# One-pass projection of restacked halves, 18 lookup fields, and squares summed by rows of 16, in a recommendation kernel on one core

## What was changed

Samples are now projected in half steps of 128.

- 18 fields are looked up (9 pairs of tables, three of them with 1250 rows), 21 are gathered: 42 gathers a step.
- Ids of the lookup fields are loaded once, cast by ACT, stored to DRAM as float16, and broadcast from there in two parts a step (`load_ids`). DVE compares four fields at a time, 1024 wide (two fields in the last group), in two parts of a group; two buffers instead of three.
- A unit is four elements of a half (six units, the last has two). PE writes its transposes into every fourth (second) column of PSUM, so that samples are outside and elements inside. ACT rounds, DVE subtracts, as before.
- New: for each j the 39 rows of the high half are copied by DMA to rows 0 to 38 (`stack_top`, by ACT) and to rows 39 to 77 (`stack_high`, by SP) of a buffer xs, the 39 rows of the low half to rows 78 to 116 (`stack_low`, by SP). One weight ws holds low weight, high weight, high weight in the same rows. One matmul of 512 columns replaces three of 256.
- ACT squares 1024 columns into a buffer with 16 numbers a sample, DVE reduces each group of 16 (`add_up`), and four such sums a half step into z.
- Dense features are loaded and split a step at a time. A step has 32 units of the timetable (L), and steps 2 to 5 are the loop. The ring for gather descriptors is set to 8192.

```diff
-PAIR_CH = [8] * 6 + [10]
+PAIR_CH = [8] * 6 + [10] * 3
+GROUPS = [(0, 1), (2, 3), (4, 5), (6, 7), (8,)]
...
+UNIT_AT = [QUADS * h + 3 * u for h in range(2) for u in range(UNITS)]
+TURN_AT = [at - 6 for at in UNIT_AT]
...
+HOT_AT = [(-9.5, -8.5), (-0.5, 0.7), (4, 5), (9.5, 10.5), (15.5, 16.5)]
...
+                def stack_high(s, h, u):
+                    sp.wait_ge(xh_ready, at_units(s) + UNITS * h + u + 1)
+                    sp.nop(nofuse=True)
+                    wait_projected(sp, s, h, u - XS)
+                    w = TB * WIDTH[u]
+                    for j in range(ROWS_J[u]):
+                        sp.dma_start(xs[u % XS][F:2 * F, j, 0:w].bitcast(F32), xh[u % 2][j:KT:J, 0:w].bitcast(F32)).then_inc(stacked[u % XS], 16)
...
+                sp.wait_ge(hot, NG)
+                load_ids(1, 1)
+                sp.dma_start(w1z[:, :], w1[0:P, :]).then_inc(rest_in, 16)
...
+                        if not first:
+                            pool.wait_ge(turned_up, at_units(s - 2) + UNITS * (h + 1))
...
-                            mm = pe.transpose(turned[u % 2][0:KT, g, h, :], x[2 * p + h][:, e0:e0 + EG * (KT - 1) + 1:EG],
-                                              ident[:, :])
+                    o = turned[u % 2][0:KT, 0:TB * WIDTH[u]].rearrange("p (b g) -> p b g", g=WIDTH[u])
+                    for g in range(WIDTH[u]):
+                        e0 = UG * u + g
+                        mm = pe.transpose(o[:, :, g], x[k][:, e0:e0 + EG * (KT - 1) + 1:EG], ident[:, :])
...
-                        pe.matmul(o, wjh[j][:, :], xh[:, u % XR, g, :], start=True, stop=False)
-                        pe.matmul(o, wjh[j][:, :], xl[:, u % XR, g, :], start=False, stop=False)
-                        mm = pe.matmul(o, wjl[j][:, :], xh[:, u % XR, g, :], start=False, stop=True)
...
+                    if n % 3 == 0:
+                        wait_stacked(pe, s, h, u)
+                    if n % 2 == 0:
+                        wait(pe, squared, (s * 2 + h) * SQUARES + n // 2 - 1)
+                    o = delta[n // 2 % 2][:, n % 2, :, :]
+                    if n < QUADS - 1:
+                        mm = pe.matmul(o.rearrange("p b g -> p (b g)"), ws[:, :], xs[u % XS][:, n % 3, :], start=True, stop=True)
...
+                    for j in range(ROWS_J[u]):
+                        act.dma_start(xs[u % XS][0:F, j, 0:w].bitcast(F32), xh[u % 2][j:KT:J, 0:w].bitcast(F32)).then_inc(stacked[u % XS], 16)
...
+                    to = sq[m // 2 % 2][:, :, 8 * (m % 2):8 * (m % 2) + 8].rearrange("p b (q g) -> p q b g", g=UG)
+                    act.activation(to, delta[m % 2][:, :, :, :], ACT.Square).then_inc(squared, 1)
...
+                    for c in range(part * ch // 2, (part + 1) * ch // 2):
+                        ins = dve.tensor_scalar(hot_of[g][:, c, :, :], idh[:, 2 * pairs[0]:2 * pairs[-1] + 2, :],
...
-                    dve.tensor_tensor(acc[p][:, :], acc[p][:, :], sq[(quad - 1) % SQ][:, :], ALU.add).then_inc(summed, 1)
...
+                    dve.tensor_reduce(zp[:, :, r], sq[r % 2], AX.X, ALU.add).then_inc(summed, 1)
+                    if r == SUMS - 1:
+                        dve.wait_ge(summed, (s * 2 + h) * SUMS + SUMS)
+                        dve.tensor_reduce(z[p][:, h * TB:(h + 1) * TB], zp[:, :, :], AX.X, ALU.add).then_inc(z_ready, 1)
```

More of the change, by code:

```diff
@@ L41 @@
 WIDE = (slice(0, 112), slice(112, KP))
-PAIR_CH = [8] * 6 + [10]
+PAIR_CH = [8] * 6 + [10] * 3
 PAIRS = len(PAIR_CH)
 N_ONEHOT = 2 * PAIRS
-MAX_CH = max(PAIR_CH)
 PARTS = 3
+GROUPS = [(0, 1), (2, 3), (4, 5), (6, 7), (8,)]
+NG = len(GROUPS)
+GROUP_OF = {k: g for g, pairs in enumerate(GROUPS) for k in pairs}
+IDS_PARTS = (slice(0, 12), slice(12, N_ONEHOT))
+IDS_LAST_GROUP = (2, NG - 1)
+GATHERS = F - N_ONEHOT
 J = 3
@@ L89 @@
 READ_LAG = -0.2
-HOT_LEAD = 2.7
-HOT_AT = [at - HOT_LEAD for kind, what, at in JOBS if kind == "look" and what[1] == 0]
-CAST_AT = max(HOT_AT) + 1
+HOT_AT = [(-9.5, -8.5), (-0.5, 0.7), (4, 5), (9.5, 10.5), (15.5, 16.5)]
+IDS_AT = (6, 17.5)
+LOOKS = 2 * PAIRS
+MLP_READS = [2, 4, 6, 7]
+MLPS = MLP_READS[-1]
 def mlp_jobs(s):
@@ L98, in mlp_jobs, with build @@
         if kind == "mlp":
-            yield n, max(at, EG - 0.6) if part >= 2 and isinstance(s, int) and s == STEPS - 1 else at
-def last_in_ring(n, ring, slot):
-    return max(m for m in range(n) if m % ring == slot)
+            yield n, at - 20 if isinstance(s, int) and s == STEPS - 1 else at
 def timetable(rows, s):
-    steps = [(at + k * EG, k, name, n) for k in (-1, 0, 1) for at, name, n in rows(s + k)
-             if START <= at + k * EG < START + EG]
+    steps = [(at + k * L, k, name, n) for k in (-1, 0, 1) for at, name, n in rows(s + k)
+             if START <= at + k * L < START + L]
     return [step[1:] for step in sorted(steps, key=lambda step: step[0])]
-LOOKS = 2 * PAIRS
-MLP_READS = [2, 4, 6, 7]
-MLPS = MLP_READS[-1]
-def build(nc, tables, ids, ids_by_field, dense_t, w_t, w1, b1, w2, b2, w3, out):
+def build(nc, tables, ids, ids_by_field, ids16, dense_t, w_t, w1, b1, w2, b2, w3, out):
     with ExitStack() as ctx:
@@ L163, in build @@
-        dense_f = acc_all[0:D, :, :].rearrange("p k c -> p (k c)")
-        y = [sb(f"y{k}", [1, NB], F32) for k in range(2)]
+        dense_f = sb("dense_f", [P, NB], F32)
+        dense = sb("dense", [P, NB], F32R)
+        y = sb("y", [1, NB], F32)
         w1z = sb("w1z", [P, H1], F32)
@@ L288, in _, with rows @@
[L288 to L292, removed]
+                    sp.dma_start(b1s[:, :], b1.rearrange("(k p) -> p k", p=P)).then_inc(bias_in, 16)
+                    sp.dma_start(b2s[:, :], b2.rearrange("(k p) -> p k", p=P)).then_inc(bias_in, 16)
+                def rows(s):
+                    todo = []
+                    if in_range(s):
+                        todo += [(at + STACK_HIGH_LAG, "stack high", U) for U, at in enumerate(TURN_AT)]
+                        todo += [(at + STACK_LOW_LAG, "stack low", U) for U, at in enumerate(TURN_AT)]
+                    if in_range(s, last=STEPS - 3):
+                        todo += [(QUADS * h - 5, "idx", h) for h in range(2)]
+                        todo += [(IDS_AT[part], "ids", part) for part in range(2)]
+                    if in_range(s, first=1, last=STEPS):
+                        todo += [(-6.4, "dense", 0)]
+                    return todo
@@ L498, in rows @@
                     if in_range(s):
-                        todo += [(TURN_AT[u] + HIGH_LAG, "high half", u) for u in range(UNITS)]
-                        todo += [(QUAD_AT[q] + SQUARE_LAG, "square", q) for q in range(QUADS)]
+                        todo += [(at + HIGH_LAG, "high half", U) for U, at in enumerate(TURN_AT)]
+                        todo += [(at + STACK_TOP_LAG, "stack top", U) for U, at in enumerate(TURN_AT)]
+                        todo += [(2 * m + 1.3, "square", m) for m in range(2 * SQUARES)]
                     if in_range(s, first=1, last=STEPS):
                         todo += [(at + JOB_LAG + READ_LAG, "read mlp", n) for n, at in mlp_jobs(s)]
-                    if in_range(s, last=STEPS - 2):
-                        todo += [(CAST_AT + 0.1 * half, "cast ids", half) for half in range(2)]
+                        todo += [(-5.2, "dense", 0)]
                     return todo
```

470 lines of the change are left out of this document (257 added, 213 removed).

## The computation

```python
e = jnp.stack([tbl_0[ids[:, 0]], ..., tbl_38[ids[:, 38]]], axis=1)      # b f e
delta = jnp.einsum('uf,bfe->bue', inner_w, e)
z = jnp.sum(delta * delta, axis=-1)
h = jnp.concatenate([z, dense_ctx], axis=1)                              # 128 + 16
h = jnp.maximum(h @ W_top1 + b_top1, 0.0)                                # 512
h = jnp.maximum(h @ W_top2 + b_top2, 0.0)                                # 256
y = h @ W_top3
```

## Baseline

| | us |
|---|---|
| device time, median of 3 runs | 967.73 |
| lowest, highest run | 964.75, 969.58 |
| span of the profiled execution | 600.5 |
| median less span | 367.2 |
| PE, DVE, ACT, POOL busy in the span | 493.2, 434.2, 256.5, 418.1 |

### One profiled run, no edit

One profiled execution on the slowest core, in us unless ns is written; L12 is line 12 of the kernel. 1 busy time (PEld: TensorE's weight loads), 2 busy tenths in 40 slices (PEclk: granted clock), 3 DMA queues, 4 the chain that ended last, 5 costly groups with the idle time before them and its releaser, 6 DMA issues.

```text
span 600.5 us, 11038 instructions
## 1 busy us (share of the span) xinstructions
PE 493.2 (82%) x4000; PEld 472.8 (79%) x4000; DVE 434.2 (72%) x821; ACT 256.5 (43%) x314; POOL 418.1 (70%) x407
## 2 busy tenths in 40 slices
PE   0045489994999699998999599987999539999997
PEld 0035489894999689988999599987999539999995
DVE  4159959984878668775888579774888519787782
ACT  1175334361545244353536244352535214455763
POOL 6777677777777777777777777777777777772000
PEclk9998789996999879997999889996999859999999
DMA  3783765211631166113731177113531851110000
GB/s 69 141 199 97 98 124 103 38 25 45 92 64 23 24 77 98 27 26 50 90 61 25 24 79 95 24 27 46 93 62 30 84 82 25 25 25 10 2 2 0
DMA packets 35560, 35.00 MB, mean 58 GB/s; under 512 B 10816, under 2 KB 27203, under 8 KB 35497
## 3 DMA queue, kind: packets, MB, share of 16 engines
q1 hardware_dynamic: 22696, 21.18, 23.2%
q0 software_dynamic: 12800, 13.13, 12.0%
q10 hardware_dynamic: 16, 0.01, 0.0%
HBM read 34.28 MB, written 0.01 MB: 57 GB/s over the span
## 4 chain that ended last, share of the span: by engine, by line
POOL 50%; PE 18%; issue 17%; DVE 5%; DMA 4%; SPq 3%; ACT 1%; POOLq 0%
POOL x_all L304 50%; PE side L346 4%; PE turned L390 3%; SPq L263 3%; PE delta L406 3%; PE delta L407 3%; PE delta L408 3%; DMA x_all<-tbl 2%; DMA x_all<-tbl,idx 2%; DVE onehot L563 2%; PE side L370 2%; DVE table L634 1%; PE side L362 1%; DVE x_all L631 1%; DVE x_all L576 1%
## 5 line engine op out<-in xcount | busy, mean ns | idle before, releaser
L304 POOL DMA_INDIRECT x_all<-tbl,idx x400 | 417.4, 1043 | 125.9 <-issue 121.4
L346 PE MATMUL side<-table,onehot 125*128 125x192 bf16 x1856 | 180.4, 259 | 54.1 <-DVE table L634 37.8
L346 PEld LDWEIGHTS side<-table,onehot 125*128 125x128 bf16 x1856 | 166.9, 105 | 60.4 <-issue 37.8
L584 DVE TENSOR_TENSOR acc_all<-acc_all,sq 128x1024 f32<-128x1024 f32 x120 | 147.3, 1227 | 57.8 <-ACT sq L479 57.3
L479 ACT ACTIVATE sq<-delta 128x1024 f32<-128x1024 f32 x120 | 123.0, 1025 | 129.7 <-PE delta L408 128.3
L406 PE MATMUL delta<-xh,wjh 117*128 117x256 f32 x512 | 155.0, 303 | 4.5 <-issue 4.5
L563 DVE TENSOR_SCALAR onehot<-idh,row_no 125x512 bf16<-125x512 f16 x464 | 144.4, 381 | 7.6 <-ACT idh L458 7.4
L407 PE MATMUL delta<-xl,wjh 117*128 117x256 f32 x512 | 145.9, 285 | 0.0
L408 PE MATMUL delta<-xh,wjl 117*128 117x256 f32 x512 | 145.9, 285 | 0.0
L390 PE MATMUL turned<-ident,x_all 128*117 128x128 f32 x352 | 92.2, 394 | 45.4 <-DMA x_all<-tbl,idx 44.9
L390 PEld LDWEIGHTS turned<-ident,x_all 128*117 128x117 f32 x352 | 83.8, 314 | 47.0 <-issue 46.2
(11 more groups left out here) (36 smaller groups left out, 129.4 us busy)
## 6 DMA issues: line engine op xcount, KB each, us to landing
idb<-ids_by_field SPq DMA_DIRECT2D x9, 1120.0 KB
x_all<-tbl,idx POOLq DMA_INDIRECT x400
idb<-ids_by_field SPq DMA_DIRECT2D x9, 448.0 KB
x_all<-tbl SPq DMA_DIRECT2D x12, 224.0 KB
idb<-ids_by_field SPq DMA_DIRECT2D x9, 130.0 KB
x_all<-tbl SPq DMA_DIRECT2D x2, 280.0 KB
w2s<-W_top SPq DMA_DIRECT2D x1, 512.0 KB, 22.9
idb<-ids_by_field SPq DMA_DIRECT2D x9, 52.0 KB
```

The source lines that it names most:

```text
L304: pool.indirect_dma_start(x_slots[k][:, f, 0:E], None, tables[f], bass.IndirectOffsetOnAxis(idx[k][:, f:f + 1], 0),).then_inc(gathered[k], 16)
L346: mm = pe.matmul(side[n % 2][:, q * PARTS * E:(q + 1) * PARTS * E], onehot[k % OHR][:, c, q, h * TB:(h + 1) * TB], table[k][:, q, c, :, :] ...
L584: dve.tensor_tensor(acc[p][:, :], acc[p][:, :], sq[(quad - 1) % SQ][:, :], ALU.add).then_inc(summed, 1)
```

## Forecast, written ahead of the run

POOL's gathers were taken to bound the kernel, then DVE after the change. Start 87 + 7 steps x 60.7 + end 52 = 564 us, 36.6 less than 600.5: 931 us, range 884 to 1000.

## Timing with the edit

New time over old: 0.965, so faster.

| | us |
|---|---|
| kernel before, median of 4 runs (lowest, highest) | 966.24 (958.9, 969.58) |
| changed kernel, median of 4 runs (lowest, highest) | 933.58 (922.75, 935.62) |
| ratio, 95% interval | 0.965 (0.957 to 0.972) |
| forecast and range | 931; 884 to 1000 |

A forecast was written before the change was run, and what follows sets the result against it.

The forecast's parts named there:

- The base: Profiled span 600.5 us against a 967.73 us median; the 367.2 us around the span were carried over unchanged.
- POOL, "I cost what is left at nothing": Gathers on POOL: 336 x 1.358 = 456 us, finished near 459; what is left of them was costed at nothing.
- The named cover: Last gathered rows arrive some 50 us before the last step can use them; gone if other engines beat 54 us a step.
- DVE 57.3 a step, which leads: DVE's compares, lookup sums and reductions: 57.3 us a step against 53.1 before, the longest engine once POOL is out of the way.
- PE 53.7: PE's lookups, transposes, projection and network: 53.7 us a step, down from 62.
- SP at 0.6 us an issue: SP's issue of copies, 78 a step: taken at 0.6 us each, 45 us a step, bounds 31 to 61.
- stays below DVE: ACT: 26.7 us a step plus issue of 34 copies; below DVE even at 0.84 us an issue (55).
- Landing 3 us, start 87: Restacking copies land in 3 us (bounds 1.8 and 9.7); first projection at 87 us (75 to 100).
- Step 60.7: One step: DVE's 57.3 us divided by 0.944, the busiest engine's share before, gives 60.7 us.
- The loop of 11.7 us for three units: Project, transpose, round, copy, land: 11.7 us over three units, 47 us a step, hidden under DVE's 57.3.
- 2: Rival, 17%: copies land late, at 9.7 us; 74 us a step, 1048 us; decides from about 7 us of landing.
- 3: Rival, 7%: strided PSUM writes make transposes twice as long; PE 65.3, step 69.2, 992 us.

The follow-up runs named there:

- e2: The changed kernel with its gathers and their id loads left out, gathered fields held constant: 645.4 us, ratio 0.673 to the kernel before.
- e3: The kernel before with its gathers and their id loads left out, gathered fields held constant: 577.4 us, ratio 0.602.
- e10: e6 with POOL's gathers spread over the step, waiting for PE's progress, two at a time (one in step 1): 712.6 us, ratio 0.744 to the kernel before.
- e6: The changed kernel with one copy for all three j where it had three, gathers kept: 892.8 us, ratio 0.944 to the kernel before.
- e9: The changed kernel without gathers and with one copy for all three j: 618.4 us, ratio 0.654 to the kernel before.

## Review

### Why the prediction was right, and where it was wrong

The sign, the size and the range held, because two large errors cancelled. The sum gave 36.6 us for the whole change: POOL out of the way, and the rest of it hidden under DVE. Measured were 32.7: eight gathers fewer gave back some 90, and the rest, which was to hide, cost some 60. That the two differ by about what the sum said is luck; the mechanism was another.

- **The base** (600.5 + 367.2 carried over): failed. A second look at the median was due: a span 38% below the time is no overhead to carry, it says that the profile shows another execution than the timed ones.
- **POOL, "I cost what is left at nothing"**: failed, and it is the main step. The named cover (last rows arrive 50 us early) was real for data; the cost is on the other engines. Gathers end near 786 us, not at 459, since POOL waits 340.5 us for transposes (first row below) of a PE that it holds.
- **DVE 57.3 a step, which leads**: 51.6 in e2. The parts agree or are smaller (rows below): reductions 2.285 us against 2.3, lookup sums 0.551 against 0.549, the 1024-wide compare 0.481 against 0.48, but these overlap: the five at 599.85 in the timeline above take 2.06 us, 0.40 apart.
- **PE 53.7**: 54.8 in e2. The first rows are groups of the changed kernel, different shapes apart (busy us, mean ns; idle before, and what ended it):

```profile
L351 POOL DMA_INDIRECT x_all<-tbl,idx x336 | 342.7, 1020 | 441.9 <-PE turned L434 340.5 <-issue 98.5 <-DMA idx<-ids 2.9
...
L619 DVE TENSOR_REDUCE zp<-sq_all 128x128 f32<-128x2048 f32 x64 | 146.2, 2285 | 53.2 <-ACT sq_all L510 34.8 <-issue 18.3
...
L599 DVE TENSOR_SCALAR onehot<-idh,row_no 125x1024 bf16<-125x1024 f16 x272 | 112.5, 481 | 18.5 <-DMA idh<-ids 18.5
...
L434 PE MATMUL turned<-ident,x_all 128*117 128x128 f32 x352 | 90.8, 383 | 30.6 <-DVE x_all L613 18.6 <-issue 11.6 <-DVE xl L607 0.2
...
L613 DVE TENSOR_REDUCE x_all<-side 128x128 f32<-128x384 f32 x144 | 78.9, 551 | 266.5 <-remote 230.0 <-PE side L393 33.7 <-issue 2.6
```

- **SP at 0.6 us an issue**: mis-sized. The median is 0.747 (row below: shortest, median and longest in ns), 58 us a step. ACT's is 0.786. There "stays below DVE" held as a sum (25.3 us busy and 34 issues are 52) and told nothing: its issues stand ahead of the squares that PE waits for.

```profile
L264 SPq DMA_DIRECT2D xs<-xh x272: 4/747/2062, 138.5 to 910.2; - x136
...
L503 ACTq DMA_DIRECT2D xs<-xh x272: 784/786/1826, 138.5 to 908.4; - x136
```

- **Landing 3 us, start 87**: 2.4 to 3.9, and the first projection at 86.5, in e2. In the timed kernel it starts at 147.9, behind 84 gathers in a row.
- **Step 60.7**: 70.1 without gathers, 110 with them. The loop of 11.7 us for three units did not hide, and no engine leads (PE 54.8, DVE 51.6 of 70.1); one copy instead of three gives back 2 us of the 9.
- **Rivals**: 2 in part (a step over 63 without gathers, by issue, not by landing over 7 us). 3 fell: a transpose of 128 columns takes 383 ns into every fourth column and 384 in e3, into neighbouring ones (medians, first and second row below), and starts 0.22 us after the one before in both. The Trainium skill's sentence (Advanced Engine Details and Errata, section PSUM Cachelines) that such a pattern slows matmuls is not borne out for these. The rival that decided, gathers that hold the other engines, was not among them.

```profile
L423 PE MATMUL turned<-ident,x_all x352: 272/383/487, 71.7 to 610.7; 128*117 128x128 f32 x176
...
L378 PE MATMUL turned<-ident,x_all x352: 367/384/486, 74.5 to 553.6; 128*117 128x128 f32 x176
```

Without the hold the change loses (577.4 to 645.4). "Faster" was earned by eight gathers fewer; the rest of the diff, taken together, cost time.

### What to carry to other kernels

Compare the profiled span with the timed median before any sum is made; where they differ by a third, ask for another execution. A gather that nobody waits for can still be the dearest instruction: look whether PE's slices fall where POOL's rise, and spread gathers over the step before cutting work elsewhere. A queue's sum says little about an issue that stands in front of another engine's buffer.

### What the runs showed of the hardware

- While POOL issues indexed gathers one behind the other, the others run on for some ten gathers and then nearly stop: from 110 to 5 matmuls in 13 us. An engine starts up to 18.8 us after the last thing that it waits for (DVE at 623.90). Of SP's 296 register and semaphore instructions, usually some 30 ns, 44 took over 0.3 us in the changed kernel; without gathers 1 of 266. Two gathers at a time with a pause cost 0.28 us each instead of 0.82 (e10 and e6, each less e9's 618.4, over 336).
- It goes by the gather and hardly by its rows (64 in place of 128 gave 5 to 20 us of some 380), and it is absent with plain loads by POOL (0.54 us each, 577.6 us).
- Issuing a copy of 39 rows cost 0.747 us on SP for 78 KB and 0.825 for 234 KB.
- Open: whether something fills up during a burst, and what, and why the execution of 600.5 us had none of it. Also what paces the 68 us of e9, where PE, DVE and copies share the chain.
